# Attention and experts in one program: the barrier between the phases taken out, expert buffers laid over attention buffers

**Profiler page.** The page is one execution under the profiler, slowest core; times in us unless marked ns, Lnnn a source line. Parts: engine busy times, 40 slices in busy tenths (PEclk is TensorE's granted clock), DMA queues, the critical chain, the costliest instruction groups (busy, mean ns, idle before and its releaser), DMA issues. The chain is left out here.

```text
span 1764.6 us, 33050 instructions
## 1 busy us (share of the span) xinstructions
PE 1670.2 (95%) x11760; PEld 1409.5 (80%) x11761; DVE 770.2 (44%) x1578; ACT 757.8 (43%) x1102; POOL 302.1 (17%) x308
## 2 busy tenths in 40 slices
PE   7999999999999999999999999718899999999986
PEld 7888888888888888888888888518687888888875
DVE  5224324334243243343342432337544456555596
ACT  3644634535436345355363463415333344332463
POOL 1001111011011011110110110122404040303143
PEclk9999999999999999999999999858999999999997
DMA  8546466475574663665645645345424353424351
GB/s 241 121 124 152 115 138 146 120 153 113 130 171 103 137 160 96 151 130 123 171 107 131 160 100 107 80 134 188 144 106 140 103 166 131 155 101 148 115 204 60
DMA packets 102415, 237.12 MB, mean 134 GB/s; under 512 B 29051, under 2 KB 31371, under 8 KB 102240
## 3 DMA queue, kind: packets, MB, share of 16 engines
q1 hardware_dynamic: 89536, 208.57, 44.7%
q0 software_dynamic: 12832, 27.88, 6.1%
HBM read 127.43 MB, written 22.05 MB: 85 GB/s over the span
## 5 line engine op out<-in xcount | busy, mean ns | idle before, releaser
L451 ACT ACTIVATE probs<-ps_scores 125x896 f32<-125x896 f32 x384 | 347.6, 919 | 145.2 <-PE ps_scores L866 144.1
L1323 PE MATMUL ps_h<-xs_hl,w_hl 128*128 128x448 f32 (+2 forms) x1536 | 279.9, 340 | 21.6 <-issue 10.6
L1323 PEld LDWEIGHTS ps_h<-xs_hl,w_hl 128*128 128x128 f32 x1536 | 257.9, 198 | 47.0 <-issue 20.2
L1338 PE MATMUL ps_y<-w_hl,hid_hl 128*112 128x512 f32 x1056 | 265.5, 404 | 4.8 <-DVE hid_hl L1237 4.8
L866 PEld LDWEIGHTS ps_scores<-q_st,k_st 96*125 96x125 f32 x1536 | 204.2, 189 | 48.1 <-issue 34.4
L866 PE MATMUL ps_scores<-q_st,k_st 96*125 96x224 f32 x1536 | 235.5, 281 | 5.7 <-DMA k_st<-kq_hl 4.6
L1338 PEld LDWEIGHTS ps_y<-w_hl,hid_hl 128*112 128x112 f32 x1056 | 186.6, 179 | 61.0 <-DVE hid_hl L1237 5.0
L1237 DVE TENSOR_TENSOR w_hl<-w_raw,w_hl 128x1024 fp32r<-128x1024 f32 x128 | 164.6, 1327 | 138.0 <-ACT w_hl L1198 138.0
L1198 ACT CAST w_hl<-w_raw 128x1024 fp32r<-128x1024 f32 x64 | 67.1, 1048 | 189.8 <-PE ps_y L1338 189.7
L1209 ACT ACTIVATE hid<-ps_h,b1s 128x448 f32<-128x448 f32 x128 | 81.2, 635 | 136.1 <-PE ps_h L1323 128.7
L884 PE MATMUL ps_o<-probs,v_sb 125*32 125x224 f32 x2304 | 130.0, 359 | 0.0
(11 more groups left out here) (189 smaller groups left out, 2110.1 us busy)
## 6 DMA issues: line engine op xcount, KB each, us to landing
k_st<-kq_hl SPq DMA_DIRECT2D x768, 93.8 KB, 2.1
w_raw<-w SPq DMA_DIRECT2D x128, 512.0 KB, 4.3
q_st<-kq_hl SPq DMA_DIRECT2D x192, 112.0 KB
ctx_raw<-ctx_t SPq DMA_DIRECT2D x32, 375.0 KB, 4.8
x_in<-x SPq DMA_DIRECT2D x16, 448.0 KB, 4.2
x_res<-x SPq DMA_DIRECT2D x16, 448.0 KB, 4.2
xrows<-rows POOLq DMA_DIRECT2D x16, 448.0 KB
out<-xn POOLq DMA_DIRECT2D x16, 448.0 KB
```

What stands on the lines that cost most here:

```text
L451: nc.scalar.activation(probs[0:SP, i % PB].rearrange("p (a h) l -> p a (h l)", a=2), ps_s[0:SP, i % 2, :, 0:2 * L], ACT.Sigmoid).then_inc( ...
L1323: last = mm(ps_h[:, f % 4, 0:n_slots], w1_hl[:, c % 2, a, k, m * P:(m + 1) * P], xs_hl[:, d, k, 0:n_slots], start=(k == 0 and n == 0), sto ...
L1338: last = mm(ps_y[0:TP, i, :], hid_hl[:, f % 4, a, i * TP:(i + 1) * TP], w2_hl[:, c % 2, d, m, :], start=(f == 0 and n == 0), stop=(f == FT ...
```

**Timings so far.**

- median of 3 executions: 1768.21 us (1767.64 to 1770.64)
- profiled execution: 1766.26 us, span 1764.6 us, granted clock 0.968
- TensorE matmul busy: 1670.2 us, 95% of the span
- VectorE busy: 770.2 us, 44%
- ScalarE busy: 757.8 us, 43%
- GpSimd busy: 302.1 us, 17%
- DMA: 237.12 MB, mean 134 GB/s
- TensorE busy in 1120 to 1160: 20.8 of 40 us
- TensorE busy in 1160 to 1180: 0 of 20 us
- TensorE busy in 1180 to 1200: 12.7 of 20 us

**Task.**

```python
x = x + attention(layernorm(x), ctx, ctx)        # 16 heads of 32
#   q, k, v = query @ Wq.T * 32**-0.5, ctx @ Wk.T, ctx @ Wv.T
#   o = sigmoid(q k^T) v ;  o @ Wo.T
x = x + experts(layernorm(x))
#   probs = softmax(xf @ W_sw + b_sw) ; routes = argmax(probs)
#   pos_tok = running count of the token's expert ; keep = pos_tok < 448
#   h = gelu(buf @ W1 + b1)                      # buf: (8, 448, 512), F = 2048
#   expert_out = h @ W2 + b2
#   final = where(keep, expert_out[route, pos], xf)
```

**Patch.** Both phases become one function, `whole`, with one block. The weights wq, wv, wk and the context tiles, v, keys, queries and probabilities of attention are allocated in a stack that is closed, and the expert buffers are then allocated over the same addresses, with gaps so that each lies over chosen buffers; waits on counts of attention (`q_proj`, `v_proj`, `k_proj`, `scores_out`, `pv_out`, `probs_ready`) keep the order. The banks of PSUM are shared in the same way. The semaphore `sent` becomes three. SyncE loads five chunks of weights of expert 0 from the end of its work on the last batch; the splits of chunks 0 and 1 stand between the last steps of attention on ScalarE and VectorE; the memsets of the gather buffers are GpSimd's; the load of the token numbers waits for the last store to `table` alone.

```diff
+        ps_h = ctx.enter_context(nc.psum_tensor("ps_four", [P, 4, 512], F32))
+        ps_o, ps_a, ps_b, ps_c = (ps_h[:, n, :] for n in range(4))
+        ps_y = ps_s[:].rearrange("p a b n -> p (a b) n")
...
+        with ExitStack() as past:
+            w_hl = {n: over(past, f"w{n}_hl", [P, 2, KC, D], F32R) for n in "qvk"}
+            ctx_hl = over(past, "ctx_hl", [P, 2, KC, S], F32R)
+            v_sb = over(past, "v_sb", [P, NS, D])
...
+        w1_raw = over(ctx, "w1_raw", [P, 4, KC, FC])
+        w2_raw = over(ctx, "w2_raw", [P, 4, NF, D])
+        w1_hl = over(ctx, "w1_hl", [P, 2, 2, KC, FC], F32R)
+        w2_hl = over(ctx, "w2_hl", [P, 2, 2, NF, D], F32R)
...
 # sync, behind the last batch
+            hold(sp, q_proj, 2 * B)
+            hold(sp, v_proj, NS * B)
+            for c in range(4):
+                load_chunk(0, c)
+            sp.dma_start(b1_sb[:], b1).then_inc(b1_in, 16)
+            hold(sp, scores_out, NI * B)
+            load_bias(0)
+            load_chunk(0, 4)
+            hold(sp, numbered, 16 + 16 * NT * B)
+            load_tokens(0)
...
 # gpsimd, behind the last batch
+            hold(pool, pv_out, NI * B)
+            nc.gpsimd.memset(xs_in[:], 0.0).then_inc(blanked, 1)
             inverse_std(var2_ready, rstd2_ready, mv2, var2, rstd2, B - 1)
+            hold(pool, scores_out, NI * B)
+            nc.gpsimd.memset(res[:], 0.0).then_inc(blanked, 1)
             scatter(B - 1)
-            hold(pool, sent, 64 * B + 16)
...
+            hold(pool, blanked, 2)
+            hold(pool, xrows_kept, 16 * B)
+            gather_slots(0)
+            hold(pool, out_kept, 16 * B)
+            expert(0, first=True)
...
 # scalar, behind the last batch
+            act.wait_ge(k_proj, 8 * B)
+            act.wait_ge(v_proj, NS * B)
+            for c in range(2):
+                split_w1(0, c)
+                split_w2(0, c)
             turned(B - 1, 0, ps_c, x2t_hi, x2_turned)
             turned(B - 1, 1, ps_b, x2t_hi, x2_turned)
             router(B - 1)
+            act.wait_ge(b1_in, 16)
+            nc.scalar.activation(b1s[:], b1_sb[:], ACT.Copy, scale=STRETCH).then_inc(b1_scaled, 1)
+            act.wait_ge(b1_scaled, 1)
+            nc.scalar.activation(gelu_first[:], mhalf[:], ACT.Gelu)
+            split_slots(0)
...
 # vector, behind the last batch
+            split_w1(0, 0)
+            split_w2(0, 0)
             residual(B - 1, 0, (ps_b, ps_a))
             residual(B - 1, 1, (ps_b, ps_a))
             norm2_stats(B - 1)
             norm2(B - 1)
             turned(B - 1, 0, ps_c, x2t_hi, x2t_lo)
             turned(B - 1, 1, ps_b, x2t_hi, x2t_lo)
+            split_w1(0, 1)
+            split_w2(0, 1)
             choose(B - 1, ps_a)
...
-            dve.wait_ge(loads_ready, 1)
+            dve.wait_ge(probs_ready, NI * B)
+            for i in range(NST):
+                v.memset(ps_y[0:TP, i, :], 0.0).then_inc(y_ready, 1)
+            split_slots(0)
+            expert(0, first=True)
...
 # vector, before (expert phase)
-            v.memset(xs_in[:], 0.0).then_inc(blanked, 1)
-            v.memset(res[:], 0.0).then_inc(blanked, 1)
-            for i in range(NST):
-                v.memset(ps_y[0:TP, i, :], 0.0).then_inc(y_ready, 1)
-            split_w1(0, 0)
-            split_slots(0)
-            split_w2(0, 0)
...
 # tensor
-            pe.wait_ge(cst_in, 32)
             turn_slots(0)
             hidden(0, 0)
+            pe.wait_ge(loads_ready, 1)
...
-        attention_phase(nc, sh, x, ctx_t, wk_t, wv_t, wq_t, wo_t, w_sw, b_sw, consts, table, xrows, loads, out_rows)
-        expert_phase(nc, sh, w1, w2, b1, b2, consts, table, xrows, loads, out_rows)
+        whole(nc, sh, x, ctx_t, wk_t, wv_t, wq_t, wo_t, w_sw, b_sw, w1, w2, b1, b2, consts, table, xrows, loads, out_rows)
```

More of the change, by code:

```diff
@@ L91, in __init__, with whole @@
         self.HALF = self.S // 2
-def attention_phase(nc, sh, x, ctx_t, wk_t, wv_t, wq_t, wo_t, w_sw, b_sw, consts, table, xrows, loads, out):
+def whole(nc, sh, x, ctx_t, wk_t, wv_t, wq_t, wo_t, w_sw, b_sw, w1, w2, b1, b2, consts, table, xrows, loads, out):
     B, L, D, S, KC, G, NS, TP, NT = sh.B, sh.L, sh.D, sh.S, sh.KC, sh.G, sh.NS, sh.TP, sh.NT
@@ L100, in attention_phase @@
     PV, PB = 3, 5
+    CH, FC = sh.CH, sh.FC
+    NST = CAP // TP
+    NF = FC // P
+    FT = CH * NF
     with ExitStack() as ctx:
@@ L166, in attention_phase, with over, gap @@
         blank = sb("blank", [P, T // P], I32)
+        b1_sb = sb("b1_sb", [P, E, FT])
+        b1s = sb("b1s", [P, E, FT])
+        gelu_first = sb("gelu_first", [TP, NT])
+        tok = sb("tok", [TP, NST], I32)
+        tok_next = sb("tok_next", [TP, NST], I32)
+        def over(stack, name, shape, dt=F32):
+            return stack.enter_context(nc.sbuf_tensor(name, shape, dt))
+        def gap(stack, name, size):
+            over(stack, name, [P, size])
+        with ExitStack() as past:
+            w_hl = {n: over(past, f"w{n}_hl", [P, 2, KC, D], F32R) for n in "qvk"}
+            w_hl["o"] = wo_hl
+            ctx_hl = over(past, "ctx_hl", [P, 2, KC, S], F32R)
+            v_sb = over(past, "v_sb", [P, NS, D])
+            kq_hl = over(past, "kq_hl", [P, 2, 2, 4 * L], F32R)
+            q_st = over(past, "q_st", [P, 4, G, L], F32R)
+            k_st = over(past, "k_st", [P, 2, 4, S], F32R)
+            probs = over(past, "probs", [P, PB, 4, L])
+        w1_raw = over(ctx, "w1_raw", [P, 4, KC, FC])
+        w2_raw = over(ctx, "w2_raw", [P, 4, NF, D])
+        w1_hl = over(ctx, "w1_hl", [P, 2, 2, KC, FC], F32R)
+        w2_hl = over(ctx, "w2_hl", [P, 2, 2, NF, D], F32R)
+        gap(ctx, "gap_ctx", 2 * KC * S - 4 * NF * D)
+        xs_in = over(ctx, "xs_in", [TP, NST, D])
+        hid = over(ctx, "hid", [P, 2, CAP])
+        gap(ctx, "gap_v", NS * D - NST * D - 2 * CAP)
+        hid_hl = over(ctx, "hid_hl", [P, 4, 2, CAP], F32R)
+        xs_hl = over(ctx, "xs_hl", [P, 2, KC, CAP], F32R)
+        res = over(ctx, "res", [TP, NST, D])
+        res_b = over(ctx, "res_b", [TP, NST, D])
+        b2_sb = over(ctx, "b2_sb", [TP, 1, D])
+        gap(ctx, "gap_k", 8 * S - (2 * NST + 1) * D)
+        y_sb = over(ctx, "y_sb", [TP, NST, D])
         cst_in, router_in = sem("cst_in"), sem("router_in")
@@ L200, in attention_phase @@
         dve_link, pool_link = sem("dve_link"), sem("pool_link")
+        xs_in_s, res_in, b2_in = sem("xs_in_s"), sem("res_in"), sem("b2_in")
+        tok_in, tok_kept, blanked = sem("tok_in"), sem("tok_kept"), sem("blanked")
+        b1_in = sem("b1_in")
+        w1_in = [sem(f"w1_in{i}") for i in range(4)]
+        w2_in = [sem(f"w2_in{i}") for i in range(4)]
+        stored = sem("stored")
+        b1_scaled = sem("b1_scaled")
+        xs_turned, xs_hi, xs_lo = sem("xs_turned"), sem("xs_hi"), sem("xs_lo")
+        w1_hi, w1_lo, w2_hi, w2_lo = sem("w1_hi"), sem("w1_lo"), sem("w2_hi"), sem("w2_lo")
+        h_out, gelu_done, h_hi, h_lo = sem("h_out"), sem("gelu_done"), sem("h_hi"), sem("h_lo")
+        y_chunk, y_ready = sem("y_chunk"), sem("y_ready")
+        res_ready = sem("res_ready")
         ident = cst[0:TP, C_ID:C_ID + TP]
@@ L339, in _, with load_chunk, load_tokens, load_bias @@
             body(B - 1, last=True)
+            def load_chunk(e, c):
+                if not (isinstance(e, int) and e == 0 and c < 4):
+                    hold(sp, w1_lo, CH * e + c - 3)
+                    hold(sp, w2_lo, CH * e + c - 3)
+                sp.dma_start(w1_raw[:, c % 4], w1[e, c]).then_inc(w1_in[c % 4], 16)
+                sp.dma_start(w2_raw[:, c % 4], w2[e, c]).then_inc(w2_in[c % 4], 16)
+            def load_tokens(e):
+                after(sp, tok_kept, e)
+                sp.dma_start(tok_next[:], slot_tokens(e), allow_slow_non_contiguous=True).then_inc(tok_in, 16)
+            def load_bias(e):
+                after(sp, res_ready, e)
+                sp.dma_start(b2_sb[:, 0, :], b2[e].partition_broadcast(TP)).then_inc(b2_in, 16)
+            hold(sp, q_proj, 2 * B)
[8 more added lines that the diff above has]
+            load_tokens(0)
+            def expert(e, first=False, last=False):
+                for c in range(5 if first else 4, CH):
+                    load_chunk(e, c)
+                    if c == 5 and not last:
+                        load_tokens(e + 1)
+                if not last:
+                    for c in range(4):
+                        load_chunk(e + 1, c)
+                    load_bias(e + 1)
+            expert(0, first=True)
+            with sp.Fori(1, E - 1) as e:
+                expert(e)
+            expert(E - 1, last=True)
         @block.gpsimd
@@ L399, in _, with gather @@
             body(B - 1, last=True)
+            hold(pool, pv_out, NI * B)
+            nc.gpsimd.memset(xs_in[:], 0.0).then_inc(blanked, 1)
             inverse_std(var2_ready, rstd2_ready, mv2, var2, rstd2, B - 1)
+            hold(pool, scores_out, NI * B)
+            nc.gpsimd.memset(res[:], 0.0).then_inc(blanked, 1)
             scatter(B - 1)
```

(135 more changed lines are left out.)

246 lines of the change are left out of this document (14 added, 232 removed).

**Estimate beforehand.** TensorE was taken to bound the kernel nearly everywhere, but a chain of small transfers where the change acts; 13 + 1.2 - 1.2 - 0.5 = 12.5 us gained gave 1755.5 us, range 1749 to 1762.

**Outcome.** Faster: a run takes 0.85% less time than it did.

The changed kernel takes 1757.08 us (median of 6, 1751.65 to 1761.56) against 1770.54 us for the kernel before in the same runs (median of 6, 1767.64 to 1774.98). The ratio is 0.9915, with a 95% interval of 0.9890 to 0.9939: 13.5 us less. The profiled execution took 1753.33 us, with a span of 1751.6 us; it was 1764.6 us.

The account below looks back on a forecast made before the run.

Parts of the forecast that it names:

- the chain to expert 0's first rows: From the last store of token numbers to TensorE's first turned rows: start at about 1173 instead of 1185.91, 13 us earlier.
- 1.2 us inside expert 0: In expert 0, paced by VectorE: one weight split less in its queue, about 1.2 us gained.
- 1.7 us of costs: Losses set against the gains: 1.2 us for GpSimd's memset and 0.5 us for new work in the last batch.
- a model of what a memset might cost: Two splits took 6.70 us beside GpSimd's 4.65 us operation; cited as GpSimd work holding VectorE up, for the memset's 1.2 us.
- one weight split less on VectorE: In expert 0, VectorE's queue has one weight split less, about 1.2 us gained.
- The store of numbers: Last store of token numbers before expert 0: issued by 1158.96 us, it lands near 1161.
- The load of numbers and its wait: Between that store's landing and the first gather: some 4 us, so the first gather goes at 1165.5.
- The last gather: Before expert 0's first turned rows: starts at 1169.4, lands in 3.5 us instead of 6.37, the weights being already in.
- the 1173 us of the sum: Start of TensorE on expert 0's first turned rows: about 1173 us instead of 1185.91.
- The memset: On the router's chain: GpSimd's second memset starts with VectorE's last normalisation and may hold VectorE up, 1.2 us lost.
- The eight split instructions in the last batch: With four loads, they fit into idle time of VectorE and ScalarE; 0.5 us lost for all this.

**Why the time was right and the account of it was not.**

**The forecast of the size held, by luck.** Forecast were 1755.5 us and a gain of 12.5 us, and measured were 1757.08 us and 13.5 us. But the sum was 13 us in the chain to expert 0's first rows and 1.2 us inside expert 0, less 1.7 us of costs. In the trace the chain including its costs gave 6.6 us (from the last output projection to the first turned rows 51.64 us became 45.01) where the sum had 11.3, and expert 0, from its first turned rows to the first hidden product of expert 1, gave 6.2 us (54.32 became 48.09) where the sum had 1.2. The two errors are of 4.7 and 5.0 us and cancelled.

**Main cause of the gain.** The gain has two halves: 6.6 us in the chain, most of it from weights that are loaded early, and 6.2 us inside expert 0, where an addition of GpSimd fell at a less costly place. The barrier is a small part. Without it the load of numbers went 5.2 us earlier behind the store, but the new memset and a later first gather took 3.2 us of that back: one program without a barrier, with weight loads and splits left where they were, has 49.50 us in the chain instead of 51.64, and took 1767.35 us beside 1769.35 us of the kernel before, with a ratio of 0.9984 whose interval reaches 1. With the weight loads early as well the chain was 43.72 us, 5.8 us less: in the trace the first gather to TensorE's first work fell from 10.30 to 6.06 us and the load of numbers to that gather from 6.58 to 4.80 us, since 4 MB of weights no longer moved beside them. In whole times this step is less certain: 1759.57 us, 7.8 us less in the medians, but about 3.4 us less by the ratios (0.9965 after 0.9984), whose intervals overlap. With the splits early too it took 1755.96 us, another 3.6 us less in the medians, and 6.8 us in the trace: 8.1 us less inside expert 0 and 1.3 us more in front of it.

**What made expert 0 shorter.** In expert 0, which computes one tile of slots, neither engine has slack: in the kernel after VectorE is busy for 26.28 and TensorE for 27.00 of the 27.00 us up to 1226 us. In the kernel before, GpSimd's addition of bias and residual (4.65 us) fell into its middle; VectorE's two splits took 6.70 us instead of 2.35, TensorE waited 4.42 us, and its granted clock was then 0.54 over 18 us, close to the level of 1.2 GHz, before it was back at 2.4 GHz. With only that addition left out, in a variant with neither early splits nor early numbers, the stretch of expert 0 fell from 56.18 to 44.42 us, and the time from a ratio of 0.9965 to one of 0.9878. So the collision costs 11.8 us there. The change did not remove it, it moved it: with chunks 0 and 1 split beforehand, the load of expert 1's numbers, which stands behind chunk 5 and thus behind these splits, is issued 0.3 us behind the first turned rows instead of 13.9 us. The gathers and the addition follow it, the addition comes 11.2 us behind the first rows instead of 25.1, TensorE still has a product to do, waits 1.75 us, and is back at the clock of 0.98 from 1199 us on. The forecast named the very rows of that collision, but took them only for a model of what a memset might cost, and never asked where the addition itself would fall. Its own term for expert 0, one weight split less on VectorE, was miscounted too: 16 splits stand in that stretch before and 13 after. These three lay beside or right behind the first hidden product of 48 matmuls, where TensorE did not wait for VectorE.

**How much of it is the place of the addition.** With only the numbers put late again, the stretch rose from 48.09 to 51.93 us, 3.8 of the 8.1 us. The other 4.3 us go with the splits, and the traces show where they lie: behind nearly the same wait (4.21 and 4.41 us) the granted clock stayed low for 6.8 us with the splits early and for 17.1 us with them late, with TensorE busy throughout. Waits and low clock account for the whole stretch. Less TensorE's wait for VectorE, and less half of the time at the lower clock, it is between 38.8 and 40.7 us in every variant: the time at the lower clock was 20.4 us in the kernel before, 13.0 in the kernel after, 16.6 with late numbers, 25.9 with late splits as well, and 7.4 with the addition left out of that. Why the clock stayed low for 17.1 us in the three traces with late splits that have the addition, and for 6.8 us or less in the four with early ones, stays open. Nor did the time follow in the test with late numbers (1755.88 against 1755.96 us, four executions each). The place of the addition is shown by the stage alone.

**The chain, term by term.** The store of numbers was given 3 us to land and its wait took 6.92 us: this is the largest mis-sized term, 3.9 us. The trace of the kernel before shows no landing of it, since the barrier covered it, so the 3 us had no row behind them. The store of 448 KB behind it is not the reason; with that store moved away it was 6.97 us, and the DMA engines moved nothing in the last 5.0 of these. The Trainium skill, "DMA: Bandwidth & Descriptors", section "Anatomy of one DMA", gives about 2.0 us of fixed cost to a transfer by GpSimd; this case measures over three times that for a store of 448 bytes in 4-byte rows, so the measurement decides. The load of numbers and its wait were given about 4.5 us and took 6.32; in the three variants where no weights moved beside it (chunk 5 behind the gathers, or the splits late) it was 4.3 to 5.0 us, so 1.3 to 2.0 us of that is weight traffic that the change itself had put beside this load. The last gather was given 3.5 us and took 2.1, which made up for 1.4 us. In all, the first turned rows came at 1180.26 us instead of the 1173 us of the sum; 1.0 us of that is from the attention phase, which ended that much later in this execution, and 2.0 us are costs in front of the store, which the sum counted apart with 1.7.

**The costs.** The memset was given 1.2 us and cost 1.7: with it moved, the store of numbers came 1.7 us earlier behind the projection (23.97 us instead of 25.71), and 1.45 us of that is the normalisation, which took 1.00 us instead of 2.45. The Trainium skill, "SBUF — State Buffer", section "Who interferes with whom", has the rule for both collisions: VectorE and GpSimd share a pair of ports under a lock, which a one-input operation on VectorE takes in its 2-port mode, and a two-input one takes against a GpSimd operation that reads SBUF. The trace agrees with it: the one-input normalisation took 1.45 us more beside a memset of 1.79 us, and a two-input subtraction took 5.61 us instead of 0.62 beside the 4.56 us addition. The eight split instructions in the last batch cost nothing that can be seen: the stretch from the projection to the last store is 25.71 us with them and 25.70 us without.

**A gain in that chain is not yet a gain.** With the memset moved and chunk 5 late, the first rows of expert 0 came 3.7 us earlier behind the projection, and the start of expert 1 came not at all earlier (93.11 against 93.10 us), because the addition then fell 14.1 us behind the first rows, TensorE waited 3.63 us instead of 1.75, and the clock then stayed low for 6.8 us instead of 3.4. Its median of 1751.57 us was taken on another chip than the 1755.96 us, and the intervals of the ratios overlap.

**What to carry to other kernels.**

When waits are taken out, rebuild the chain with the landing time of every link read from the trace, the ones too that the barrier had covered; if no row shows a link, widen the range for it. Then follow what is released earlier to where it lands: here an addition on GpSimd whose result was needed only at the end of the expert cost 11.8 us in one place, while in another TensorE waited 1.75 us behind it and then had the low clock for 3.4 us. Take a collision between two engines as a cost of its place, and ask which engine waits behind it there. And when a forecast comes true, check its terms against the stages: here two errors of 5 us hid each other.

**What the runs showed of the hardware.**

- An operation of 4.6 us on GpSimd cost 11.8 us of TensorE's progress: first the wait of 4.41 us, then 42 matmuls in 10 us at a clock of 0.51 where 68 were done in 10 us at 1.00. The low clock lasted 17.1 us, though TensorE was busy throughout.
- A store of 112 numbers of 4 bytes by GpSimd releases its waiter 6.9 to 7.3 us after its issue in all seven traces of the kernel after and its variants, with a store of 448 KB behind it or without one.
- The load of 448 numbers took 4.3 to 5.0 us from its issue to the first gather with no weights beside it, and 6.1 to 6.3 us with 1 MB of weights issued right behind it.
- With the first rows of expert 0 the clock did not come back at once: it was at 1.00 only 3.4 us behind them in the trace of the kernel before, and 7.4 to 9.9 us in the seven others. So rows that come earlier are at first computed at the lower clock.
- The last batch, from output projection to output projection, took either 69.2 to 69.9 us or 71.5 to 71.6 us, the latter in both traces of the changed kernel and in the one with late loads. In all of them TensorE had waited 4.3 to 4.9 us for stacked keys; in the long ones a group of 24 short matmuls some 8 us behind that wait still took 2.4 to 2.5 us instead of 1.3, since the low clock lasted 10.2 us instead of 6.8. The variant with only the numbers late has a short one though its last batch is that of the changed kernel, so a difference of this size between two single executions can't be put down to an edit.
